# Placing a slot's three probability transposes one by one between its other matrix products

### What does this kernel compute?

```python
q_hk = (hidden_q @ Wq.T).reshape(Bv, Sv, H, K)             # H = 16, K = 128
q_big = jnp.einsum('bshk,hkq->bshq', q_hk, w_kc_q)         # then rope
kv_r = _apply_rope(kv_c, sin_k[None], cos_k[None])         # 375 keys of width 128
q_r = jnp.einsum('bshq,hqr->bhsr', q_big, W_qr)
k_r = jnp.einsum('bld,hdr->bhlr', kv_r, W_kr)
scores = jnp.einsum('bhsr,bhlr->bhsl', q_r, k_r)
attn = jax.nn.softmax(scores, axis=-1)
ctx_c = jnp.einsum('bhsl,bld->bhsd', attn, kv_r)
ctx_lat = jnp.einsum('bhsd,hkd->bhsk', ctx_c, w_kc_kv)
...
x = x + jnp.tanh(g_xattn[0]) * attention(layernorm(x))
x = x + jnp.tanh(g_ffn[0]) * ffn(layernorm(x))
```

### What was edited?

`turn_probs` now makes one turn at a time. `context` and `project_out` take the tile to be turned, and place the turns among their own products: in a context slot one behind the first product of each of the three key pieces; in a slot without a context, one behind each of the three matmuls of the first output product. A slot with neither keeps its turns together behind the scores. The waits of a group stand ahead of its first turn, as before, and its signal goes out with the last.

```diff
-        def turn_probs(m):
-            pe.wait_ge(scaled, m + 1)
-            if m >= 2:
-                pe.wait_ge(p_low, m - 1)
-            for j in range(LJ):
-                mm = nc.tensor.transpose(probs_out(m)[:, j, :], probs[:, m % PR, j * LP:(j + 1) * LP], ident[:, :])
-            mm.then_inc(p_turned, 1)
-
-        def context(k):
+        def turn_probs(m, j):
+            if j == 0:
+                pe.wait_ge(scaled, m + 1)
+                if m >= 2:
+                    pe.wait_ge(p_low, m - 1)
+            mm = nc.tensor.transpose(probs_out(m)[:, j, :], probs[:, m % PR, j * LP:(j + 1) * LP], ident[:, :])
+            if j == LJ - 1:
+                mm.then_inc(p_turned, 1)
+
+        def context(k, turn):
...
                 nc.tensor.matmul(ctxT_out, k_high, p_h, start=(j == 0), stop=False)
+                if turn is not None:
+                    turn_probs(turn, j)
                 nc.tensor.matmul(ctxT_out, k_high, p_l, start=False, stop=False)
                 mm = nc.tensor.matmul(ctxT_out, k_low, p_h, start=False, stop=(j == LJ - 1))
...
-        def project_out(q):
+        def project_out(q, turn):
...
             nc.tensor.matmul(out_rows, high, w["Wvo"][:, h, 0, :], start=(h == 0), stop=False)
+            if turn is not None:
+                turn_probs(turn, 0)
             nc.tensor.matmul(out_rows, high, w["Wvo"][:, h, 1, :], start=False, stop=False)
+            if turn is not None:
+                turn_probs(turn, 1)
             mm = nc.tensor.matmul(out_rows, low, w["Wvo"][:, h, 0, :], start=False, stop=(h == H - 1))
             if h % CH == CH - 1:
                 mm.then_inc(part_used, 1)
+            if turn is not None:
+                turn_probs(turn, 2)
...
-            if LAG <= m < NM + LAG:
-                turn_probs(m - LAG)
+            turn = m - LAG if LAG <= m < NM + LAG else None
+            if turn is not None and context_at(m) is None and sent(m - 1) == sent(m):
+                for j in range(LJ):
+                    turn_probs(turn, j)
+                turn = None
             if context_at(m) is not None:
-                context(context_at(m))
+                context(context_at(m), turn)
+                turn = None
             if wvo_at(m) is not None:
                 output_weight(wvo_at(m))
             for q in range(sent(m - 1), sent(m)):
-                project_out(q)
+                project_out(q, turn)
+                turn = None
```

### What did one profiled run look like?

One profiled execution on the slowest core, in us unless ns is written; L12 is line 12 of the kernel. 1 busy time (PEld: TensorE's weight loads), 2 busy tenths in 40 slices (PEclk: granted clock), 3 DMA queues, 4 the chain that ended last, 5 costly groups with the idle time before them and its releaser, 6 DMA issues. The chain is left out here.

```text
span 2037.6 us, 31736 instructions
## 1 busy us (share of the span) xinstructions
PE 1962.4 (96%) x9955; PEld 1521.1 (75%) x9955; DVE 1584.2 (78%) x3337; ACT 1040.9 (51%) x2387; POOL 1556.9 (76%) x1304
## 2 busy tenths in 40 slices
PE   5999999999999999899999999999999999969998
PEld 5667667777777677579989999899998888853443
DVE  6987888888887777687777777777777767649997
ACT  3343222222222222476666666676666656539996
POOL 3446777777776665599989998899899888736886
PEclk9999999999999999899999999999999999989999
DMA  4211333333321210344222212221222122126776
GB/s 131 73 59 60 104 90 91 90 90 91 90 69 58 81 43 37 119 117 142 56 67 63 68 46 68 63 66 48 73 58 68 50 65 55 34 78 132 174 165 140
DMA packets 241848, 166.60 MB, mean 82 GB/s; under 512 B 185339, under 2 KB 216469, under 8 KB 240789
## 3 DMA queue, kind: packets, MB, share of 16 engines
q1 hardware_dynamic: 241684, 164.59, 30.0%
HBM read 93.75 MB, written 48.24 MB: 70 GB/s over the span
## 5 line engine op out<-in xcount | busy, mean ns | idle before, releaser
L455 POOL TENSOR_TENSOR rope<-rope,rope_sin 128x448 f32<-128x448 f32 x384 | 447.1, 1180 | 269.8 <-DVE rope_sin L703 205.5
L998 POOL TENSOR_SCALAR probs<-probs,r_sum 128x375 f32<-128x375 f32 x448 | 560.7, 1257 | 102.9 <-DVE r_sum L1199 102.4
L1193 DVE TENSOR_REDUCE neg_max<-bank 128x1 f32<-128x375 f32 x448 | 243.1, 543 | 174.6 <-PE bank L1034 171.1
L1122 ACT ACTIVATE probs<-bank,neg_max 128x375 f32<-128x375 f32 x448 | 260.2, 581 | 115.0 <-DVE neg_max L1193 114.6
L1130 ACT CAST pT<-bank 125x384 fp32r<-125x384 f32 x448 | 215.5, 481 | 156.0 <-PE bank L1041 150.9
L1203 DVE TENSOR_TENSOR pT<-bank,pT 125x384 fp32r<-125x384 f32 x448 | 245.3, 548 | 53.2 <-ACT pT L1130 52.5
L700 DVE TENSOR_TENSOR rope<-bank,cos_q_sb 128x448 f32<-128x448 f32 x384 | 236.4, 616 | 57.9 <-PE bank L463 57.4
L1041 PE MATMUL bank<-ident,probs 128*125 128x128 f32 x1344 | 221.4, 274 | 6.7 <-DVE pT L1203 5.3
L581 ACT CAST q_high<-bank 128x448 fp32r<-128x448 f32 x128 | 68.0, 531 | 310.9 <-PE bank L463 310.7
L1041 PEld LDWEIGHTS bank<-ident,probs 128*125 128x125 f32 x1344 | 207.4, 186 | 15.4 <-issue 14.7
L461 PE MATMUL bank<-xT,WqT 128*128 128x448 f32 x512 | 197.0, 385 | 11.2 <-DVE xT L649 7.0
(11 more groups left out here) (126 smaller groups left out, 4486.5 us busy)
## 6 DMA issues: line engine op xcount, KB each, us to landing
absorbed_scratch<-absorbed SPq DMA_DIRECT2D x128, 224.0 KB, 2.1
s_then_weights_then_keys<-absorbed_scratch SPq DMA_DIRECT2D x128, 224.0 KB, 3.8
s_then_weights_then_keys<-in_L_ffn_w SPq DMA_DIRECT2D x8, 1024.0 KB, 6.3
s_then_weights_then_keys<-in_x SPq DMA_DIRECT2D x32, 224.0 KB, 2.6
wo_then_x_rows<-in_x SPq DMA_DIRECT2D x28, 256.0 KB, 4.6
x_scratch<-wo_then_x_rows SPq DMA_DIRECT2D x28, 256.0 KB, 2.1
x_in<-x_scratch SPq DMA_DIRECT2D x28, 256.0 KB, 3.1
out<-out_rows SPq DMA_DIRECT2D x28, 256.0 KB, 2.4
```

The costliest lines, as they stand in the source:

```text
L455: nc.gpsimd.tensor_tensor(rope[:, v % RS, j, :], rope[:, v % RS, j, :], rope_sin[:, j, :], ALU.add).then_inc(summed, 1)
L998: nc.gpsimd.tensor_scalar(probs[:, m % PR, :], probs[:, m % PR, :], r_sum[:, 1, m % LAG:m % LAG + 1], None, ALU.mult).then_inc(scaled, 1)
L1122: nc.scalar.activation(probs[:, m % PR, :], score_in(m), ACT.Exp, bias=neg_max[:, m % LAG:m % LAG + 1], accum_out=r_sum[:, 0, m % LAG:m % ...
L1193: nc.vector.tensor_reduce(neg_max[:, m % LAG:m % LAG + 1], score_in(m), AX.X, ALU.max, negate=True).then_inc(maxed, 1)
```

### What were the times without the change?

| | |
|---|---|
| runs before | 2047.75 us median of 3 (2045.34 to 2050.44) |
| profiled execution | 2039.87 us, span 2037.6 us, mean granted clock 0.992 |
| TensorE matmuls | 1962.4 us busy, 96% of the span |
| TensorE weight loads | 1521.1 us, 75% |
| VectorE | 1584.2 us, 78% |
| GpSimd | 1556.9 us, 76% |
| ScalarE | 1040.9 us, 51% |
| turns, L1041 | 1344 matmuls, 274 ns each, 221.4 us busy |

### What happened to the run time?

Change in run time: +0.82%.

| | before | changed | ratio, 95% interval |
|---|---|---|---|
| median | 2047.01 us (4 runs) | 2064.38 us (2060.39 to 2067.86, 4 runs) | 1.0082 [1.0063, 1.0101] |

The change costs 17 us. The profiled execution after took 2067.86 us (span 2065.9 us, granted clock 0.990). From the first to the last scores of the attention it runs 968.6 us, where the kernel before took 949.5 us; the rest of the longer span lies in stages that the change doesn't touch.

The account below looks back on a forecast made before the run. TensorE was taken as the bound, busy 199.32 of 200 us. Turn costs of 0.33 us per slot before and after gave net 0, with 1 to 3 us allowed for new waits: 2049 us, 8 in 10 between 2036 and 2063.

Parts of the forecast that it names:

- TensorE's own work stays the same: On TensorE, three weight loads of 0.11 us stay exposed per slot, 0.33 us grouped or spread; net 0 for 448 slots.
- The strongest way to the other side: A turn between long products costs only streaming, about 0.07 us, saving 54 us, about 1994 us; chance of faster 0.18.
- How late the turns would be: The last turn of a group comes 1.4 us later in context slots and 0.7 us later in output slots.
- What the lateness costs: Probability copy and exponent slip, but results are wanted one to four slots later; mostly absorbed, 1 to 3 us of new waits.

### Why was the prediction wrong?

The forecast was no change, 2049 us within 2036 to 2063; measured were 2064.38 us against 2047.01, 0.8% slower.

**The main cause.** In output slots the three turns end 0.7 us later, and VectorE and GpSimd, which do their jobs in a fixed order, pass that on to results that have nothing to do with the turns. In the fourth slot of a sequence VectorE's copy of the turned probabilities begins later, so does the pass on the next sequence's keys that stands behind it, the fifth tile's row maximum, and the reciprocal of the fourth tile's sum, for which GpSimd's divide waits. GpSimd works from there without a gap to the low part of the queries, which comes 0.7 us late, and TensorE's scores of the eleventh tile wait for it: 18.4 us of waiting at the weight loads in the attention against 2.6 us before. Three runs show it. Turns spread in output slots only: 2062.19 us. No turn spread at all, but the group placed behind the first head's products: 2060.05 us. The changed kernel with only the low query part moved ahead of one divide on GpSimd: 2051.25 us, 13 of the 17 us back. In the profiled execution the slots ahead of the eleventh tiles are 11.2 us longer in sum, of 19.1 us for the whole attention; the swap on GpSimd takes these 11.2 us away, with the turns as late as before it.

**That TensorE's own work stays the same** was right. The prediction gave a turn 0.11 us wherever it stands, since each turn exposes one weight load, its successor's, in a group as among products. After, a turn started at 1204.06 and the product behind it took over at 1204.17; the output products kept their 0.23 us, and a context slot of nine products and three turns took 2.67 us before and 2.68 after (medians of the third slot of a sequence). The Trainium skill ("TensorE: Matmul & The Clock Gate", section "LDWEIGHTS (loading the stationary operand)") puts a weight load at the number of its columns over 1.2, in ns: as an estimate, 104 to 107 ns for the 125 and 128 columns here. The trace agrees as far as two loads start 0.11 us apart, while its rows give a single load 0.19 us. No run tells whether it is the load or the turn itself that takes the 0.11 us; for the sum it makes no difference.

**The strongest way to the other side**, 54 us saved since a turn between long products would cost 0.07 us, did not come about: it costs 0.11 us. The 0.07 us was not what it was said to be worked out from: 128 columns at the rate of 448 in 0.20 us are 0.057 us, which would have made it 71 us.

**How late the turns would be** was right: 0.7 us in output slots, by the medians from 0.74 to 1.43 us after the slot's start, and 1.4 us in context slots, from 0.73 to 2.16.

**What the lateness costs is the step that failed.** The prediction said that the results are wanted one to four slots later, so that most of the slip is absorbed, and allowed 1 to 3 us for new waits; it measured 17 us. It looked at the turned probabilities and at the exponent, each with its own consumer. It did not follow the fixed order of the engines past those two: an engine that starts a job late starts everything behind it late until a gap takes it up. The low query part, twelve passes and seven slots away, had at most 0.25 us to spare, and GpSimd, 182.26 of 200 us busy in the kernel before, had no gap on the way in which to catch up. The exponent, which the prediction did look at, was no link: the fifth tile's was ready for its divide with 1.5 us to spare. The trace before showed that such waits were near: the scores waited for this low part six times already, 2.6 us in all. That 0.7 us at the turns became just 0.7 us at the low query part is partly chance: VectorE's copy began only 0.5 us later, and the pass behind it took 0.3 us longer.

**Context slots** have twice the delay, 1.4 us, and cost a fifth: spread there alone, the kernel took 2050.18 us against 2046.87. Here, too, the cost isn't where the prediction saw it. The context's first matmul lost the 0.33 us of turns that used to stand ahead of it and waits 6.5 us in all for the low probabilities, where no such wait was listed before; the waits at the turns themselves fell from 11.9 to 8.4 us. That this makes the 3 us is read from these waits, and no run tested it.

**The last 4.5 us**, the kernel with the earlier low query part (2051.25 us) against the one before (2046.70 us beside it), have a place too. Where a tile of output rows is complete, VectorE empties its bank behind its late copy of the turned probabilities (or behind the pass on the next keys that this copy delays), and TensorE's first product of the next tile waits for the bank. Six slots are longer for that, three by 1.1 and three by 0.8 us: 5.8 us of the changed kernel's loss and, left as they were, 5.8 us in the kernel with the earlier low query part, whose attention is 4.6 us longer in all. With the turns of context slots alone spread, none of the six is over 0.3 us longer. Putting the turns back ahead of the products in three of them took 0.3 us off each and gave 2049.50 us, too close to 2051.25 to tell by the times. No run took VectorE's late copy out of the way of the bank, so this rests on the traces.

### What carries over to other kernels?

Where an engine is 99% busy, reordering its work without removing any has little to win and may lose; here each short matmul cost 0.11 us wherever it stood, so moving the same number of them gained nothing. When work ends later, don't stop at its reader: follow every engine's fixed order from the late job on, above all through an engine with few gaps (GpSimd here, 91% busy), to the result with the least to spare; it can belong to another tile or another sum. In the trace that is the wait that already shows a little.

A removed wait should be judged by the list of waits and not by the time alone: the pass put ahead on VectorE cured 18.4 us of waiting to 3.4 and grew another from 6.1 to 14.3.

### What did the runs show of the hardware?

The pass of two VectorE instructions on the keys' sines took 1.42 us in the sequence shown of before and 1.71 us after, with the same operands, 0.29 us of the 0.8 us by which the row maximum behind it is late. With the pass put ahead of VectorE's copy it took 1.10 us in the same sequence. GpSimd's own pass on the keys ran beside it for 1.14, 1.30 and 0.36 us in these three. So the pass was the longer, the more of GpSimd's ran beside it; that one slows the other is only a guess here, as no run changed the overlap alone.
